# Sorted-tile stage of an expert block: straight GpSimd and VectorE programs, one wide row per token, x gathered eight tiles ahead

**Trace summary.** How to read it: one execution, slowest core, us unless ns; L and a number is a source line. 1 busy time by engine, 2 the same in 40 slices (tenths; PEclk the granted TensorE clock), 3 DMA queues, 4 the chain that set the end, 5 groups by cost and what they waited for, 6 DMA issues and landing times. The chain is left out here.

```text
span 853.9 us, 13631 instructions
## 1 busy us (share of the span) xinstructions
PE 798.5 (94%) x4108; PEld 680.0 (80%) x4109; DVE 480.3 (56%) x884; ACT 230.8 (27%) x422; POOL 262.8 (31%) x365
## 2 busy tenths in 40 slices
PE   7787877899999999999999999999999999999993
PEld 6665666678778888888888888889899989899992
DVE  7656555676535669664554555675464654554621
ACT  4222221134212132111121122334243343333410
POOL 2255555542006100020000000273554454534332
PEclk9999999999999999999999999999999999999997
DMA  8121333344310010130110110356664554735421
GB/s 278 44 93 62 111 111 135 98 163 153 85 38 21 24 38 1 38 99 0 37 37 0 37 37 0 115 173 205 188 210 149 183 155 142 236 103 186 126 77 46
DMA packets 67040, 86.08 MB, mean 101 GB/s; under 512 B 17500, under 2 KB 45148, under 8 KB 67008
## 3 DMA queue, kind: packets, MB, share of 16 engines
q0 software_dynamic: 16000, 47.10, 16.4%
q1 hardware_dynamic: 51008, 38.58, 15.1%
HBM read 64.59 MB, written 24.72 MB: 105 GB/s over the span
## 5 line engine op out<-in xcount | busy, mean ns | idle before, releaser
L1234 PE MATMUL ps<-area_b,area_a 128*128 128x512 f32 x1032 | 241.9, 390 | 0.0
L1234 PEld LDWEIGHTS ps<-area_b,area_a 128*128 128x128 f32 x1032 | 193.3, 188 | 40.2
L1359 PE MATMUL ps<-area_a 128*128 (+5 forms) x1152 | 179.4, 311 | 0.0
L1359 PEld LDWEIGHTS ps<-area_a 128*128 128x128 f32 (+1 forms) x1152 | 167.3, 180 | 3.5
L1269 PE MATMUL ps<-area_a 128*128 128x512 f32 x528 | 127.6, 390 | 0.0
L1171 PE MATMUL ps<-area_a,area_b 128*128 x456 | 119.0, 412 | 1.0 <-ACT area_b L538 1.0
L902 DVE TENSOR_TENSOR acc<-acc,ps 128x512 f32<-128x512 f32 x176 | 114.9, 682 | 2.0 <-PE ps L1269 2.0
L1269 PEld LDWEIGHTS ps<-area_a 128*128 128x128 f32 x528 | 98.7, 188 | 20.7 <-DVE area_a L704 0.4
L1171 PEld LDWEIGHTS ps<-area_a,area_b 128*128 128x128 f32 x456 | 86.8, 197 | 18.7 <-issue 1.2
L913 DVE TENSOR_TENSOR gated<-gated,ps 128x512 f32<-128x512 f32 x44 | 30.2, 687 | 122.7 <-PE ps L1234 122.7
L1372 PE MATMUL ps<-area_b 128*128 (+2 forms) x360 | 90.0, 395 | 0.0
(11 more groups left out here) (162 smaller groups left out, 719.9 us busy)
## 6 DMA issues: line engine op xcount, KB each, us to landing
raw_u<-in_L_ffn_w_up_gate SPq DMA_DIRECT2D x32, 256.0 KB
raw_u<-n_L_ffn_shared_w_up_gate SPq DMA_DIRECT2D x22, 256.0 KB
acc<-in_ctx SPq DMA_DIRECT2D x4, 1024.0 KB, 8.9
acc<-x_rows SPq DMA_DIRECT2D x4, 1024.0 KB, 9.4
raw_d<-in_L_ffn_w_down SPq DMA_DIRECT2D x16, 256.0 KB
acc<-h_rows SPq DMA_DIRECT2D x12, 256.0 KB, 4.6
raw_d<-in_L_ffn_shared_w_down SPq DMA_DIRECT2D x11, 256.0 KB
raw_u<-in_L_ffn_w_up_gate SPq DMA_DIRECT2D x14, 192.0 KB
```

The lines of the kernel that those rows point to most:

```text
L1234: mm = pe.matmul(ps[:, g, :], weights[:, g, w, k, :], h2_t[:, b, m, k, :], start=(i == 0), stop=(i == 3 * KD - 1))
L1359: mm = pe.matmul(ps[0:m, g, 0:n], up_w[:, c, g, w, k, 0:m], g_t[:, e % 2, a, k, t0 * P:t1 * P], start=(i == 0), stop=(i == 3 * KD - 1))
```

**Starting point.**

| | before |
|---|---|
| median of three runs | 855.37 us (854.76 to 856.5) |
| span of the profiled execution | 853.9 us |
| PE busy, share of the span | 798.5 us, 94% |
| DVE busy / POOL busy | 480.3 us / 262.8 us |
| 50.0 to 176.5 us (tile stage): PE busy | 100.39 of 126.5 us, mean granted clock 0.96 |
| the same stretch: DVE busy / POOL busy | 75.34 us / 72.36 us |
| 176.5 to 250 us (entry to the shared expert): PE busy | 73.41 of 73.5 us |
| share of `DMA rows<-h_rows,g_idx` in the chain that ended last | 3% of the span |

**Reference program.**

```
x  = x + experts_by_token_id(layernorm(x))     # 4 experts, silu(h Wg) * (h Wu), then Wd; Wg = Wu = Wd = ctx[e]
h2 = layernorm(x)                              # x: 4*512 tokens x 512
logits = h2 @ router                           # 8 experts, top 2, softmax of the two, capacity 640
routed = sum_k w_k * (silu(gate) * up) @ w_down[e_k]       # I = 352
shared = (silu(h2 gate_s) * up_s) @ shared_w_down          # J = 1408
out = x + routed + shared
```

**Change tried.** VectorE and GpSimd run the 19 tiles as straight code, with constants in all waits and index columns read in place (no staging copies). x1 and h2 of a tile lie side by side in one buffer of width 2 * 516, four tiles deep, and one scatter stores both to one DRAM tensor when h2 is done. x goes into eight slots in acc and is gathered eight tiles ahead. GpSimd's order in a tile becomes gather, root of x1, root of x four tiles on, scatter; VectorE takes the next x statistics before the gating product. The reload of x1 block 0 moves behind that of h2 block 3; the routed experts gather rows of 516 instead of 512 elements.

```diff
-    x1_rows = nc.dram_tensor("x1_rows", (T, D + 1), F32).ap()
-    h2_rows = nc.dram_tensor("h2_rows", (T, D), F32).ap()
+    W = D + 4
+    xh_rows = nc.dram_tensor("xh_rows", (T, 2 * W), F32).ap()
+    half_rows = xh_rows.rearrange("t (h w) -> (t h) w", h=2)
...
+        xh = rows[:, 0:8 * W].rearrange("p (s w) -> p s w", s=4)
+        def x_in(k):
+            return acc[:, k % 8 if k % 8 < 4 else 8 + k % 8]
...
             load_h2(2)
-            load_x1(0)
             hold(s_x1, GT)
             load_h2(3)
+            load_x1(0)
             hold(s_tt, 2 * BT)
             load_x1(1)
...
-            def gather(k, q, c):
-                hold(s_x1, k - 3)
-                pool.tensor_copy(get_now[:, c:c + 1], get1[:, bass.ds(k, 1)]).then_inc(s_get, 1)
-                hold(s_get, k + 1)
-                pool.indirect_dma_start(x_in[:, c], None, xf,
-                                        bass.IndirectOffsetOnAxis(ap=get_now[:, c:c + 1], axis=0),
...
+            def gather(k):
+                if k < 8:
+                    pool.wait_ge(s_ct, 2 if k < 4 else 2 * EC)
+                else:
+                    pool.wait_ge(s_x1, k - 7)
+                pool.indirect_dma_start(x_in(k), None, xf,
+                                        bass.IndirectOffsetOnAxis(ap=get1[:, k:k + 1], axis=0),
+                                        bounds_check=T - 1, oob_is_err=False).then_inc(s_xin[k % 8], 16)
+            def scatter(k):
+                pool.wait_ge(s_tok, k + 1)
+                pool.wait_ge(s_h2, k + 1)
+                pool.indirect_dma_start(xh_rows, bass.IndirectOffsetOnAxis(ap=put1[:, k:k + 1], axis=0),
+                                        xh[:, k % 4], None, bounds_check=T - 1, oob_is_err=False
+                                        ).then_inc(s_xh[k % 4], 16)
...
-            def pool_step(i, q, c):
-                if inside(i, 0, GT - 4):
-                    gather(i + 4, q + 1, c)
-                if inside(i, 0, GT):
-                    scatter_x(i, c % 2, 2 * q + c // 2)
-                    root(s_st2, mv2, ve2, s_ve2, rstd2, s_rs2, i)
-                    scatter_h(i, c % 2)
-                if inside(i, -4, GT - 4):
-                    root(s_st1, mv1, ve1, s_ve1, rstd1, s_rs1, i + 4)
...
+            for i in range(GT):
+                if i + 8 < GT:
+                    gather(i + 8)
+                root2(i)
+                if i + 4 < GT:
+                    root1(i + 4)
+                scatter(i)
...
-                    pool.indirect_dma_start(g_in[:, t], None, h2_rows,
+                    pool.indirect_dma_start(g_in[:, t], None, half_rows,
...
-            def dve_rest(i, q, c):
+            def dve_rest(i):
                 if inside(i, -2, GT - 3):
-                    norm_x(i + 3, (c + 3) % 4)
+                    norm_x(i + 3)
                 if inside(i, -1, GT - 1):
                     lo_a1(i + 1)
                 if inside(i, 0, GT):
-                    stats_x1(i, c)
+                    stats_x1(i)
+                if inside(i, -4, GT - 4):
+                    stats_x(i + 4)
                 if inside(i, -2, GT - 2):
-                    after(dve, s_sl1, i + 3)
-                    dve.tensor_tensor(gated[:, 0], gated[:, 0], ps[:, 2, :],
-                                      ALU.mult).then_inc(s_a1, 1)
+                    times_u(i + 2)
                 if inside(i, -2, GT - 3):
                     lo_h1(i + 3)
                 if inside(i, 0, GT):
-                    norm_x1(i, q, c)
-                if inside(i, -4, GT - 4):
-                    stats_x(i + 4, q + 1, c)
+                    norm_x1(i)
```

More of the change, by code:

```diff
@@ L84, in routed_block_program @@
     NC = len(CH)
-    ROUNDS = (GT - 4) // 4
     NB = 4
@@ L140, in routed_block_program, with x1, h2 @@
         gated = sb("gated", [P, 2, D])
[L141 to L145, removed]
-        logit_rows = rows[0:2 * E, 0:T]
-        g_in = rows[:, 0:CT * D].rearrange("p (s d) -> p s d", s=CT)
-        ahead_u = rows[:, CT * D:CT * D + 2 * KD * CH[2]].rearrange("p (g k m) -> p g k m", g=2, k=KD)
-        ahead_d = rows[:, 8 * D:9 * D]
+        rows = sb("rows", [P, 8 * W + D])
+        xh = rows[:, 0:8 * W].rearrange("p (s w) -> p s w", s=4)
+        xh_pads = rows[:, 0:8 * W].rearrange("p (s w) -> p s w", w=W)[:, :, D:W]
+        h1 = rows[:, 8 * W:8 * W + D]
+        h2_last = rows[:, 0:4 * D].rearrange("p (s d) -> p s d", s=4)
+        logit_rows = rows[0:2 * E, 0:T]
+        g_in = rows[:, 0:CT * W].rearrange("p (s w) -> p s w", s=CT)
+        ahead_u = rows[:, CT * W:CT * W + 2 * KD * CH[2]].rearrange("p (g k m) -> p g k m", g=2, k=KD)
+        ahead_d = rows[:, 8 * W:8 * W + D]
+        def x_in(k):
+            return acc[:, k % 8 if k % 8 < 4 else 8 + k % 8]
+        def x1(c):
+            return xh[:, c, 0:D]
+        def h2(c):
+            return xh[:, c, W:W + D]
         def h2_in(u):
-            return (acc[:, 8 + u % 4], acc[:, 4 + u % 4], acc[:, 8 + u % 4], x_in[:, u % 4])[u // 4]
+            return (acc[:, 8 + u % 4], acc[:, 4 + u % 4], acc[:, 8 + u % 4], h2_last[:, u % 4])[u // 4]
         def is_first(j, b):
@@ L198, in routed_block_program @@
         get1 = sb("get1", [P, GT + 1], I32)
-        get_now = sb("get_now", [P, 4], I32)
-        put_now = sb("put_now", [P, 2], I32)
         part1, part2 = sb("part1", [P, 6]), sb("part2", [P, 6])
@@ L231, in routed_block_program @@
         s_const = sem("const_ready")
-        s_passed = [sem(f"waits_passed_{who}") for who in ("dve", "pool", "sp")]
+        s_passed = [sem(f"waits_passed_{who}") for who in ("pool", "sp")]
         s_ids = sem("ids_landed")
@@ L244, in routed_block_program @@
         s_idx = sem("index_column_staged")
[L245 to L248, removed]
+        s_xin = [sem(f"x_rows_landed{c}") for c in range(8)]
+        s_xh = [sem(f"xh_rows_stored{c}") for c in range(4)]
+        s_pad = sem("row_pads_cleared")
         s_part1, s_st1, s_ve1, s_rs1, s_h1 = (sem("part1_ready"), sem("stats1_ready"), sem("vareps1_ready"),
@@ L289, in hold @@
                 if not isinstance(count, int):
-                    apart(sp, s_passed[2])
+                    apart(sp, s_passed[1])
             def load_shared(q):
@@ L324, in _, with rows_of_block @@
             load_shared(1)
-            def rows_of_block(b, stored):
+            def rows_of_block(b):
                 tiles = ((b + 1) * N - 1 + (EC - 1) * (P - 1)) // P + 1
-                for c in range(2):
-                    hold(stored[c], 16 * ((tiles + 1 - c) // 2))
+                for c in range(4):
+                    hold(s_xh[c], 16 * ((tiles + 3 - c) // 4))
             def load_h2(b):
-                rows_of_block(b, s_hout)
+                rows_of_block(b)
                 for u in range(b * BT, (b + 1) * BT):
-                    sp.dma_start(h2_in(u), h2_rows[u * P:(u + 1) * P, :]).then_inc(s_hin[u % 8], 16)
+                    sp.dma_start(h2_in(u), xh_rows[u * P:(u + 1) * P, W:W + D]).then_inc(s_hin[u % 8], 16)
             def load_x1(b):
-                rows_of_block(b, s_xout)
                 sp.dma_start(acc[:, b * BT:(b + 1) * BT, :],
-                             x1_rows[b * N:(b + 1) * N, 0:D].rearrange("(r p) d -> p r d", p=P)).then_inc(s_yin[b], 16)
+                             xh_rows[b * N:(b + 1) * N, 0:D].rearrange("(r p) d -> p r d", p=P)).then_inc(s_yin[b], 16)
             load_h2(0)
@@ L355, in _ @@
             load_x1(3)
-            sp.dma_start(tok_f[:, :].unsqueeze(2), x1_rows.rearrange("(t p) d -> p t d", p=P)[:, :, D:D + 1],
+            sp.dma_start(tok_f[:, :].unsqueeze(2), xh_rows.rearrange("(t p) d -> p t d", p=P)[:, :, D:D + 1],
                          allow_slow_non_contiguous=True).then_inc(s_tokin, 16)
@@ L372, in hold @@
                 if not isinstance(count, int):
-                    apart(pool, s_passed[1])
+                    apart(pool, s_passed[0])
             pool.memset(ident[:, :], 0.0).then_inc(s_const, 1)
@@ L395, in _ @@
                       allow_small_or_imprecise_dtypes=True).then_inc(s_const, 1)
-            def gather(k, q, c):
-                hold(s_x1, k - 3)
-                pool.tensor_copy(get_now[:, c:c + 1], get1[:, bass.ds(k, 1)]).then_inc(s_get, 1)
-                hold(s_get, k + 1)
-                pool.indirect_dma_start(x_in[:, c], None, xf,
-                                        bass.IndirectOffsetOnAxis(ap=get_now[:, c:c + 1], axis=0),
-                                        bounds_check=T - 1, oob_is_err=False).then_inc(s_xin[c], 16)
@@ L407, in scatter_x @@
[L407 to L422, removed]
+            pool.memset(xh_pads, 0.0).then_inc(s_pad, 1)
+            def gather(k):
[6 more added lines that the diff above has]
+                                        bounds_check=T - 1, oob_is_err=False).then_inc(s_xin[k % 8], 16)
@@ L424, in root @@
+            def scatter(k):
[4 more added lines that the diff above has]
+                                        ).then_inc(s_xh[k % 4], 16)
```

(137 more changed lines are left out.)

**Effect.**

| | before | after |
|---|---|---|
| median | 855.75 us (854.76 to 856.5, 4 runs) | 819.91 us (818.65 to 821.36, 4 runs) |
| span of the profiled execution | 853.9 us | 819.6 us |

The account below looks back on a forecast made before the run. In the tile stage TensorE should be the limit but waits for VectorE, which waits for GpSimd. From 855.4 us, less 27 of waits and 3 of clock, plus 4 for late x1 block 0: 829 us, range 819 to 843 us.

Parts of the forecast that it names:

- TensorE waits for VectorE, and VectorE for GpSimd: Tile stage: 16 of 19 tiles begin with TensorE waiting for VectorE's normalised h1, 30.4 us in all; VectorE waits for GpSimd.
- one scatter less, the root ahead of it and earlier gathers: GpSimd's tile work: these, with staging copies removed and earlier x statistics, let VectorE's work fit under 6.4 us a tile.
- 27 of the 30.4 us come back: Tile stage: 27 us of TensorE's 30.4 us of waits for the normalised h1 go; some short waits stay.
- 3 us of clock: Tile stage: about 3 us more saved, as TensorE without pauses should hold the full clock; the mean was 0.96.
- 4 us are given back where x1 block 0 now queues behind h2 block 3: End of tile stage: the block lands some 9 us after VectorE wants it; TensorE's other work covers part, 4 us charged.
- the wider h2 rows might double the later gathers: Routed experts' gathers of 516-element rows: strongest way to slower; about 26 us of gathers doubled would give 857 us.

**Why the prediction had the sign and the place right and the size too small.**

**The main cause.** Before, a tile took as long as a ring of steps on GpSimd, each of which starts when the one before lets it: scatter of h2, root, index copy, gather, index copy, scatter of x1, root, VectorE's normalisation, and from the start again. One turn took 8.37 us in the tiles written out ahead of the loop and behind it and 9.0 us in the loop's tiles, where TensorE needs 6.43 us. The largest part of the gain is that the two index copies, and the waits of 0.84 and 0.79 us between a copy and the DMA that reads it, are gone. With only the rounds written out the kernel before took 851.15 us; with the indices read in place besides it took 825.15 us: 26.0 of the 35.8 us, its ring down to 7.09 us. Written-out rounds alone are worth 4.3 us. The stretch from the second to the eighteenth tile says the same: 139.70 us before, 135.82 us with the rounds written out, 115.48 us with the indices in place besides and 104.56 us with the whole change. So 3.9 us of its gain are the straight code's, 20.3 us the copies' and 10.9 us the rest's.

**That TensorE waits for VectorE, and VectorE for GpSimd: right.** Of the 30.4 us that TensorE waited for the normalised h1, 1.0 us is left, and tiles follow one another at 6.43 us.

**That one scatter less, the root ahead of it and earlier gathers bring the gain together with the copies: too generous to these three parts.** They are worth the last 10.9 us of the stretch, from a ring of 7.09 us to less than TensorE's 6.43 us, and two different halves of them are each enough. With two scatters in place of the wide row, but the new order and the deep gathers, the kernel took 822.49 us, no measurable difference, and the stretch 104.57 us. With the root order, the place of the x statistics and the gather distance all as before, but the wide row, it took 821.51 us and the stretch 104.92 us. They lean on each other, though. With the statistics early and x only four tiles ahead the kernel took 850.36 us, as VectorE waited 51.8 us for landings; with the gathers deep and only the root back behind the scatter, 833.65 us. A changed kernel with only the index copies put back wasn't run.

On the landings of gathers the Trainium skill, Perfetto Trace Analysis, section "DMA Instruction — SWDGE (GPSIMD)", says that the profiler's end of such a DMA is the end of writing its descriptors, not of moving the data. The trace agrees in so far as the row's end isn't the landing: with x four tiles ahead and the statistics early, the gather's row is 1.03 us long and VectorE waited for its data until 3.6 us after its start.

**That 27 of the 30.4 us come back, and 3 us of clock: too small, by 5 us.** Between the second and the eighteenth tile the stretch fell from 139.70 to 104.56 us, 35.1 us. Its waits were 27.9 us (the 30.4 less 2.5 ahead of the first tile), and all of them went: the 1.0 us that stayed lies ahead of this stretch. Three of TensorE's groups of twelve matmuls had taken longer than the usual 3.00 us (timeline before: start us, us):

```profile
93.81 4.58 PE L1171 MATMUL ps<-area_a,area_b 128*128 x12
...
112.26 4.08 PE L1171 MATMUL ps<-area_a,area_b 128*128 x12
...
139.36 4.15 PE L1171 MATMUL ps<-area_a,area_b 128*128 x12
```

Each stood behind a wait of 2.40 to 2.51 us, and around them (93.40 to 98.24, 111.49 to 116.17 and 138.59 to 143.35 us) the mean granted clock was 0.65, 0.68 and 0.66, so partly the lower level of 1.2 GHz; waits of 2.31 and 2.39 us elsewhere had no such group behind them. With the transposes beside them that made some 4.7 us. After, the engine never paused in this stretch, the mean granted clock was 1.00 in place of 0.96, and every group took 3.02 us. The remaining 2.5 us are mostly overlap, by an estimate from the rows: without a wait a row starts 0.16 us before the modelled end of the one ahead (44.34 against 41.48 + 3.02 us after), and 15 waits had cost that too, 2.4 us.

**The start was missing from the sum: 3.8 us.** Before, the first four gathers each had a copy and a wait of 0.79 to 0.94 us ahead of them, and the first root came after the fourth, at 23.36 us. After, a gather that follows another starts 0.30 us after its end, the first root comes after the second of them, at 19.54 us, and the transposes of the second tile's gated result came 3.8 us earlier, at 34.70 us. That the copies were what held up the start is shown by the run with written-out rounds and the indices in place: all four gathers still precede its first root (20.61 us), and it reached the same transposes at 34.37 us, against 39.56 us with the copies. Not all of the 3.8 us need be the change's: TensorE's last group ahead of the tiles already began 1.3 us earlier (17.93 against 19.20 us), and over the eight traces it begins between 17.93 and 19.38 us.

**That 4 us are given back where x1 block 0 now queues behind h2 block 3: right in mechanism, 5.5 us in size.** VectorE waited 6.87 us for the block, where some 9 us had been reckoned, and TensorE 4.03 us for VectorE. The 4 us had been charged without a working, so that they meet this pause is partly luck. What the charge left out came behind the pause: the next eight transposes and twelve matmuls took 1.61 and 4.33 us in place of 1.03 and 3.00, at a mean granted clock of 0.72 from 175.9 to 182 us. The run with the indices in place, which loads block 0 early, has 9.99 us between its first two groups of down matmuls, the kernel before 10.00 us, the changed kernel 14.60 us. A changed kernel with the block loaded first wasn't run.

**That the wider h2 rows might double the later gathers: they didn't.** The routed experts' gathers landed after a median of 4.8 us, 4.7 before; TensorE's waits for them from 400 us on came to 1.7 us, 2.3 before. (The time given for this case, 857 us, doesn't follow from its own numbers: 829 + 26 = 855 us.)

So the sum was -3.8 - 35.1 + 5.5 - 0.9 = -34.3 us of span (the last term is the part from the first router matmul on), where -27 - 3 + 4 = -26 had been forecast; the time, 819.91 us, lay at the low end of the range given, 819 to 843 us, and 9 us under the 829 us forecast.

**What occupancy would have said.** The Trainium skill, Perfetto Trace Analysis, section "Identifying the Most-Contended Engine", takes occupancy as the sign of the bottleneck, for GpSimd and VectorE too. This trace differs: from the second to the eighteenth tile of the kernel before, TensorE's matmuls were busy 111.81 of 139.70 us and its weight loads 88.70, VectorE 84.06 and GpSimd 79.60, the least of the three engines, and yet the period was GpSimd's. Its ring is made of busy time, waits behind its own copies and one answer of VectorE; the measurement decides.

**What to carry to other kernels.**

Where an engine waits for a second one that waits for a third, lay out one period of the third's rows and add starts, not busy times: the steps with no slack between them are the ring, and shortening the ring counts only until it is down to the next engine's period. Several shortenings are not worth their sum, and a reordering that uses up slack (here early statistics) may need its partner (deeper gathers) to be safe. After the ring is cut, look at the loads that the faster stage now collides with: here a reload moved behind another gave back 5.5 us.

**What the runs showed of the hardware that was not expected.**

In these traces an indirect DMA on GpSimd starts late after anything that it has to wait for: in the written-out tiles 0.79 to 0.84 us after the end of an index copy of 0.2 us on GpSimd itself, and 0.88 us after the end of VectorE's normalisation (91.35 + 0.54 to 92.77 us in the changed kernel). Where it waited for nothing it started 0.2 to 0.5 us after the instruction ahead. Small instructions that wait start much sooner: the root's first half 0.09 us after VectorE's statistics (95.29 + 0.18 to 95.56 us in the changed kernel), its second half 0.09 us after the first (154.97 + 0.19 to 155.25 us before). A copy that reads as 0.2 us thus held up the ring by 0.6 us and more: 1.28 us for two. The width of the rows hardly mattered to GpSimd: the scatter of 2 * 516 elements a row took it 1.06 us, that of 512 elements 1.03 us.
